# Inverse norms of q and k: one power instruction on GpSimd in place of a VectorE seed and three Newton rounds

## The chip, the cores and the metric

One core of a Trainium2 chip runs the whole program. The metric is the device time of one execution in microseconds (us). The engines are named as in the profile: PE is TensorE, DVE is VectorE, ACT is ScalarE, POOL is GpSimd, SP is SyncE, which only issues DMAs here.

## The reference

Two blocks, each an attention and a mixture of experts that gates it. The change lies in the first attention: 16 sequences of 256 tokens, width 128, 16 heads of 64, causal, with ALiBi and two null keys per head. q and k are divided by their length before the scores:

```python
def _l2norm(t):
    return t / jnp.maximum(jnp.linalg.norm(t, axis=-1, keepdims=True), 1e-12)
...
q = (xn @ w_q).reshape(b, n, HEADS, DIM_HEAD).transpose(0, 2, 1, 3)
k, v = jnp.split(xn @ w_kv, 2, axis=-1)
...
q = _l2norm(q) * q_scale
k = _l2norm(k) * k_scale
sim = jnp.einsum('bhid,bhjd->bhij', q, k) * ATTN_SCALE
# + ALiBi, causal mask, softmax, times v, times w_out
```

Of one sequence that is 256 tokens x 16 heads x 2 (q and k) = 8192 lengths. Tokens lie on the 128 partitions, so they stand in a tile of 128 x 64 numbers.

## The kernel before

The work runs in stages: a start (norms of the input, transposes, the weights of the null keys), then the first attention in 16 steps, one for each sequence, then the first experts (after step 14; step 15 comes behind them), the second attention, the second experts, and the output. All order is written by hand: each engine has its own program, and semaphores join them. Steps 2 to 13 are a loop of six times two steps on PE, ACT and DVE; on POOL steps 2 to 9 are a loop of four times two, and steps 10 to 13 stand one by one since they also scatter rows for the experts.

Inside a step PE goes over the eight pairs of heads (c = 0 to 7): scores of the next pair, transposes of the probabilities, their product with V, and, as `ring_in`, a share of the projections for the sequences one and two ahead. The projections of q and k for sequence b + 2 are evacuated to `raw` by ACT (L1090). POOL squares them (`squares`, L701), DVE sums the squares into `ss` (`sums`, L1223), and at c = 6 DVE makes a first guess of 1/sqrt (`seeds`, L1230 to L1236). At the start of the next step POOL refines it (`normalise`, L711, twelve small operations on 128 x 64 numbers, each of which waits for the one before) and multiplies q and k by it (L716, eight operations on 128 x 512). PE then transposes the result (`("qk", i, 1)` in `RING_USES`, L830), two tiles at c = 1 and the others up to c = 4. Further on in the step POOL does `squares` and `scale_out` (L731), and in steps 10 to 13 six indirect DMAs (`scatter_rows`, L405). `null_scores` on DVE (c = 3) reads the inverse norms too, and waits for the last Newton operation.

Of the kernel before, what the change touches and what calls it, by code (L numbers as in the profile page):

```python
# [14 lines left out]
F32, I32 = mybir.dt.float32, mybir.dt.int32  # L15
ACT, ALU, AX = mybir.ActivationFunctionType, mybir.AluOpType, mybir.AxisListType
# [19 lines left out]
RSQRT_MAGIC = float(0x5F3759DF)  # L36
# [41 lines left out]
def block_kernel(nc, a):  # L78
# [7 lines left out]
    with ctx:  # L86
# [37 lines left out]
        def take(n, rows=P):  # L124
            at[0] += n
            assert at[0] <= ARENA, at[0]
            return arena[0:rows, at[0] - n:at[0]]
# [19 lines left out]
        xa = take(2 * N).rearrange("p (i n) -> p i n", i=2)  # L147
        ss = take(64).rearrange("p (t n) -> p t n", t=2)
        rn = take(64).rearrange("p (t n) -> p t n", t=2)
        nw1, nw2, c15 = take(64), take(64), take(64)  # L150
        xh = take(64).rearrange("p (t n) -> p t n", t=2)
        nkT = take(2 * H)
        snr = take(64)
        nsn = take(128).rearrange("p (i n) -> p i n", i=2)
# [47 lines left out]
            "const_in", "x_in0", "x_in1", "gate_in", "gate1_in", "w_in", "zero_done", "xe_zero", "ones_ready", "c15_ready", "dve_step",  # L202
            "stats_ready", "xn_ready", "xn2_ready", "xn2b_ready", "tok_T", "tok_evac", "tok2_T", "tok2_evac", "logits_full", "mask_ready",
            "rank_full", "rank_evac", "scale_ready", "nk_ready", "nk_full", "nk_evac", "wqT_full", "wqT_evac", "wn_full", "wn_evac", "owner_ready", "slots_ready", "scattered",
            "xa_in0", "xa_in1", "ring_full", "ring_evac", "sq_done", "ss_done", "seed_done", "newton", "qn_done", "seed_step", "pn_scaled",
            "sn_full", "s_full", "scores_seen", "ttr_done", "sn_step", "exp_done", "nsub_done", "pn_done", "den_step", "pt_full",
            "pt_evac", "comb_ready", "comb_seen", "sp_seen", "comb_full", "comb_evac", "recip_out", "recip_in", "o_full", "o_evac", "o_scaled",
            "y_full", "y_evac",
# [479 lines left out]
        def _(pool):  # L688
            pool.memset(zeros, 0.0).then_inc(S["zero_done"], 1)
            pool.memset(ones[:, :], 1.0).then_inc(S["ones_ready"], 1)  # L690
            pool.memset(c15, 1.5).then_inc(S["c15_ready"], 1)
            pool.wait_ge(S["c15_ready"], 1)

            def squares(a_, use, slots=range(NQ)):
# [7 lines left out]

            def normalise(a_):

                pool.wait_ge(S["seed_done"], a_ + 1)
                y, n = rn[:, :, :].rearrange("p t n -> p (t n)"), 0
                x = xh[:, :, :].rearrange("p t n -> p (t n)")
                for _ in range(3):
                    for out, i0, i1, op in ((nw1, y, y, ALU.mult), (nw2, nw1, x, ALU.mult),
                                            (nw1, nw2, c15, ALU.add), (y, y, nw1, ALU.mult)):  # L710
                        pool.tensor_tensor(out, i0, i1, op).then_inc(S["newton"], 1)  # L711
                        n += 1
                        pool.wait_ge(S["newton"], a_ * 12 + n)
                for t in range(2):
                    for k in range(4):
                        pool.tensor_tensor(raw[:, t, 512 * k:512 * k + 512].rearrange("p (h d) -> p h d", d=DH),  # L716
                                           raw[:, t, 512 * k:512 * k + 512].rearrange("p (h d) -> p h d", d=DH),
                                           rn[:, t, 8 * k:8 * k + 8].unsqueeze(2).to_broadcast([P, 8, DH]),
                                           ALU.mult).then_inc(S["qn_done"], 1)
# [497 lines left out]
        def _(v):  # L1217
# [7 lines left out]

            def seeds(a_):

                x, y, half = (m[:, :, :].rearrange("p t n -> p (t n)") for m in (ss, rn, xh))
                v.wait_ge(S["ss_done"], (a_ + 1) * NQ)
                v.tensor_scalar(x, x, 1e-24, None, ALU.max).then_inc(S["seed_step"], 1)  # L1230
                v.wait_ge(S["seed_step"], a_ * 2 + 1)
                v.tensor_scalar(half, x, -0.5, None, ALU.mult)
                v.tensor_scalar(y.bitcast(I32), x.bitcast(I32), 1, None, ALU.logical_shift_right)\
                 .then_inc(S["seed_step"], 1)
                v.wait_ge(S["seed_step"], a_ * 2 + 2)
                v.tensor_scalar(y.bitcast(I32), y.bitcast(I32), -1.0, RSQRT_MAGIC,  # L1236
                                ALU.mult, ALU.add).then_inc(S["seed_done"], 1)


            for h in range(2):  # L1240
# [36 lines left out]
            def null_scores(b, p):  # L1277

                v.wait_ge(S["sn_full"], b + 1)
                v.wait_ge(S["newton"], b * 12 + 12)  # L1280
                for t in range(2):
                    ins = v.tensor_tensor(snr[:, 32 * t:32 * t + 32].rearrange("p (h n) -> p h n", n=2),
                                          MISC[:, 32 * t:32 * t + 32].rearrange("p (h n) -> p h n", n=2),
                                          rn[:, t, 0:H].unsqueeze(2).to_broadcast([P, H, 2]), ALU.mult)
                ins.then_inc(S["sn_step"], 1)
                v.wait_ge(S["sn_step"], b * 3 + 1)
                v.scalar_tensor_tensor(out=nsn[:, p], in0=snr, scalar=-1.0, in1=nbias, op0=ALU.mult,
                                       op1=ALU.subtract).then_inc(S["sn_step"], 1)
                v.wait_ge(S["sn_step"], b * 3 + 2)
                v.tensor_reduce(nmn[:, p], nsn[:, p].rearrange("p (h n) -> p h n", n=2), AX.X, ALU.min).then_inc(S["sn_step"], 1)  # L1290
                v.wait_ge(S["sn_step"], b * 3 + 3)
# [271 lines left out]
```

## Time and profile before

| what | value |
|---|---|
| median of 3 runs | 1235.57 us (1233.18 to 1236.33) |
| the profiled execution's own time | 1235.83 us |
| its span in the profile | 1234.0 us |
| busy: PE, DVE, ACT, POOL | 1005.0, 682.8, 661.0, 611.6 us |
| mean granted clock of PE | 0.918 of full speed |
| one attention step (between two equal places of neighbouring steps) | 39.8 or 41.4 us |

The span is the time from the first to the last instruction that the profile holds; the execution's own time is 1.83 us longer. A share of busy time is a mean over stages: what a change to a step is worth is read inside the step.

### The profile page before, as it was taken

How to read it: one execution, taken by the hardware profiler on the slowest of the kernel's cores; microseconds unless marked ns; L12 is line 12 of the kernel's file. 1: busy time of each engine (PE TensorE's matmuls, PEld its weight loads, DVE VectorE, ACT ScalarE, POOL GpSimd, SP SyncE). 2: the span in 40 equal slices, each digit the busy share in tenths (PEclk: the TensorE clock that was granted, in tenths of full speed). 3: DMA queues.
4: the chain of work that ended last, by engine and by line, in shares of the span. 5: the costliest groups of instructions: out<-in, count | busy, mean ns of one | idle time of the engine just before them, and what ended most of it. 6: DMA issues, size and time to landing. Idle time of an engine off the chain costs nothing.

```text
span 1234.0 us, 23519 instructions
## 1 busy us (share of the span) xinstructions
PE 1005.0 (81%) x6705; PEld 742.0 (60%) x6705; DVE 682.8 (55%) x2576; ACT 661.0 (54%) x1935; POOL 611.6 (50%) x720
## 2 busy tenths in 40 slices
PE   0798999999999999999999899924759299998310
PEld 0555566666666666566666699723758289998300
DVE  6748767667766676667667322516465112222653
ACT  4646766766677666675677455522324044544510
POOL 0455756576647565686688300374067800000775
PEclk9989999999999999999999999965579699999665
DMA  8300110111011101120112677260013357775132
GB/s 281 118 1 5 40 40 6 36 40 39 5 35 39 40 5 34 40 52 18 43 44 50 176 226 234 74 153 9 12 61 103 123 148 225 233 228 154 52 81 72
DMA packets 94860, 104.15 MB, mean 84 GB/s; under 512 B 9888, under 2 KB 81216, under 8 KB 94528
## 3 DMA queue, kind: packets, MB, share of 16 engines
q1 hardware_dynamic: 88640, 90.75, 26.3%
q0 software_dynamic: 6144, 12.60, 3.5%
q8 instruction: 22, 0.36, 0.1%
q14 instruction: 54, 0.44, 0.1%
HBM read 77.23 MB, written 21.89 MB: 80 GB/s over the span
## 4 chain that ended last, share of the span: by engine, by line
PE 56%; POOL 17%; issue 10%; DVE 8%; ACT 5%; DMA 3%; POOLq 0%; SPq 0%; DVEq 0%; ACTq 0%
PE bank L824 11%; PE bank L494 8%; PE bank L483 8%; PE bank L840 7%; POOL expert_rows L405 6%; PE bank L867 5%; POOL arena L413 5%; PE bank L855 4%; PE bank L830 4%; PE bank L892 4%; ACT arena L1106 2%; POOL XN L413 2%; DVE arena L1301 1%; POOL arena L711 1%; POOL arena L701 1%
## 5 line engine op out<-in xcount | busy, mean ns | idle before, releaser
L1106 ACT ACTIVATE arena<-arena 128x128 f32<-128x128 f32 (+1 forms) x512 | 226.9, 446 | 106.8 <-DVE arena L1301 106.6
L1301 DVE CUSTOM_DVE_ANT_0 arena<-bank,arena 128x128 f32<-128x128 f32 (+1 forms) x512 | 183.1, 413 | 143.8 <-PE bank L840 130.4
L701 POOL TENSOR_TENSOR arena<-arena 128x512 f32<-128x512 f32 x128 | 132.2, 1042 | 190.5 <-ACT arena L1090 178.4
L824 PE MATMUL bank<-arena 128*128 128x512 f32 x384 | 207.5, 630 | 4.8 <-ACT arena L1095 2.5
L413 POOL DMA_INDIRECT arena<-expert_out,slots x64 | 65.6, 1025 | 169.8 <-DMA expert_out<-arena 150.6
L1310 DVE COPY arena<-bank 128x384 f32<-128x384 f32 x256 | 130.2, 550 | 26.3 <-PE bank L855 25.7
L523 ACT ACTIVATE arena<-bank,arena 128x256 f32<-128x256 f32 x248 | 96.9, 475 | 85.4 <-PE bank L483 85.2
L405 POOL DMA_INDIRECT expert_rows<-XN,slots x96 | 93.8, 977 | 76.2 <-DVE slots L380 48.0
L1090 ACT ACTIVATE arena<-bank 128x512 f32<-128x512 f32 x192 | 112.9, 588 | 33.7 <-PE bank L824 33.6
L716 POOL TENSOR_TENSOR arena<-arena 128x512 f32<-128x512 f32 x128 | 130.3, 1052 | 1.3
L543 DVE TENSOR_TENSOR arena<-bank,arena 128x256 f32<-128x256 f32 x62 | 26.3, 425 | 183.8 <-PE bank L494 180.7
L840 PE MATMUL bank<-arena 64*128 64x128 f32 (+1 forms) x1024 | 119.3, 352 | 9.5 <-DVE arena L1301 8.9
L494 PEld LDWEIGHTS bank<-arena 128*128 128x128 f32 x992 | 120.2, 192 | 6.0 <-ACT arena L523 2.9
L855 PEld LDWEIGHTS bank<-const,arena 128*128 128x128 f32 x768 | 90.6, 141 | 55.1 <-issue 55.0
L494 PE MATMUL bank<-arena 128*128 128x128 f32 x992 | 120.9, 275 | 2.1 <-ACT arena L523 2.1
L483 PE MATMUL bank<-arena 128*128 128x256 f32 x496 | 120.4, 387 | 0.2 <-DVE arena L535 0.2
L867 PE MATMUL bank<-arena 128*64 128x256 f32 (+1 forms) x1024 | 111.5, 339 | 1.7 <-DVE arena L1310 1.2
L840 PEld LDWEIGHTS bank<-arena 64*128 64x128 f32 x1024 | 67.5, 187 | 64.4 <-issue 40.6
L855 PE MATMUL bank<-const,arena 128*128 128x128 f32 x768 | 105.3, 273 | 0.0
L867 PEld LDWEIGHTS bank<-arena 128*64 128x64 f32 x1024 | 62.2, 136 | 62.7 <-issue 39.9
L483 PEld LDWEIGHTS bank<-arena 128*128 128x128 f32 x496 | 91.3, 194 | 11.2 <-DVE arena L535 1.0
L1106 ACT ACTIVATION_READ_ACCUMULATOR arena<-arena 128x1 f32 x512 | 97.5, 190 | 0.0
(217 smaller groups left out, 1542.2 us busy)
## 6 DMA issues: line engine op xcount, KB each, us to landing
arena<-in_wp SPq DMA_DIRECT2D x62, 514.0 KB, 3.3
arena<-recip_rows SPq DMA_DIRECT2D x32, 512.0 KB, 6.8
arena<-expert_rows SPq DMA_DIRECT2D x62, 128.0 KB, 2.8
expert_out<-arena SPq DMA_DIRECT2D x62, 128.0 KB, 3.2
expert_rows<-arena SPq DMA_DIRECT2D x1, 4992.0 KB, 26.0
arena<-in_b SPq DMA_DIRECT2D x62, 64.0 KB, 3.4
arena<-in_alibi SPq DMA_DIRECT2D x1, 2048.0 KB, 10.2
arena<-RA SPq DMA_DIRECT2D x16, 128.0 KB, 2.1
```

Source lines behind the costliest of these rows:

```text
L405: pool.indirect_dma_start(xe[:, :], bass.IndirectOffsetOnAxis(ap=slots[:, k, i:i + 1], axis=0), XN[:, i, :], None, bounds_check=NBLK1 * BL ...
L413: pool.indirect_dma_start((GA[:, k, i, :] if layer else XN[:, i, :]), None, ye[0:rows, :], bass.IndirectOffsetOnAxis(ap=slots[:, k, i:i + ...
L483: mm = pe.matmul(HB[2 * (q % 2) + c // 2][:, (c % 2) * BLK:(c % 2 + 1) * BLK], wb[:, q, c * P:(c + 1) * P], xbT[:, q % 2, :], start=True, ...
L494: mm = pe.matmul(YB[p][:, t * D:(t + 1) * D], hT[:, p, c * BLK + t * P:c * BLK + (t + 1) * P], wb[:, q, DFF + c * D:DFF + (c + 1) * D], st ...
L701: pool.tensor_tensor(sq[:, i % 2], r, r, ALU.mult).then_inc(S["sq_done"], 1)
L716: pool.tensor_tensor(raw[:, t, 512 * k:512 * k + 512].rearrange("p (h d) -> p h d", d=DH), raw[:, t, 512 * k:512 * k + 512].rearrange("p ( ...
L824: mm = pe.matmul(RING[bnk][:, :], xa[:, p, t * P:(t + 1) * P], wqkv[:, 512 * k:512 * k + 512], start=True, stop=True)
L840: mm = pe.matmul(SBANK[k][:, P * t:P * t + n], qT[r:r + 64, p, c, t * P:(t + 1) * P], kT[r:r + 64, p, c, 0:n], start=True, stop=True)
L855: mm = pe.transpose(TBANK[k][:, P * j:P * j + P], SPb[:, c % 2, 384 * k + P * j:384 * k + P * j + P], ident)
L867: mm = pe.matmul(OB[64 * k:64 * k + 64, N * (c % 2) + P * j:N * (c % 2) + N], Vt[:, p, j, DH * h:DH * h + DH], PTb[:, c % 2, 384 * k + N * ...
L1106: ins = act.activation(w, w, ACT.Exp, bias=nm[:, p, 16 * t + h:16 * t + h + 1], scale=-1.0, accum_out=den[:, p, 16 * t + h:16 * t + h + 1])
L1301: ins = v.tensor_tensor_reduce(out=SPb[:, c % 2, 384 * k + P * t:384 * k + P * t + n], in0=SBANK[k][:, P * t:P * t + n], in1=alibi[:, h, N ...
```

## The change

POOL computes the inverse norms with one `tensor_tensor` whose operation is a power: the floored sum of squares to the power -0.5, the exponent coming from a tile of -0.5. DVE keeps only the floor at 1e-24. The tiles `nw1`, `nw2`, `c15` and `xh` go, `mhalf` comes; the semaphore `newton`, which counted twelve a step, becomes `inv_norm`, which counts one.

```diff
             def normalise(a_):
                 pool.wait_ge(S["seed_done"], a_ + 1)
-                y, n = rn[:, :, :].rearrange("p t n -> p (t n)"), 0
-                x = xh[:, :, :].rearrange("p t n -> p (t n)")
-                for _ in range(3):
-                    for out, i0, i1, op in ((nw1, y, y, ALU.mult), (nw2, nw1, x, ALU.mult),
-                                            (nw1, nw2, c15, ALU.add), (y, y, nw1, ALU.mult)):
-                        pool.tensor_tensor(out, i0, i1, op).then_inc(S["newton"], 1)
-                        n += 1
-                        pool.wait_ge(S["newton"], a_ * 12 + n)
+                x, y = (m[:, :, :].rearrange("p t n -> p (t n)") for m in (ss, rn))
+                pool.tensor_tensor(y, x, mhalf, ALU.pow).then_inc(S["inv_norm"], 1)
+                pool.wait_ge(S["inv_norm"], a_ + 1)
...
             def seeds(a_):
                 v.wait_ge(S["ss_done"], (a_ + 1) * NQ)
-                v.tensor_scalar(x, x, 1e-24, None, ALU.max).then_inc(S["seed_step"], 1)
-                v.wait_ge(S["seed_step"], a_ * 2 + 1)
-                v.tensor_scalar(half, x, -0.5, None, ALU.mult)
-                v.tensor_scalar(y.bitcast(I32), x.bitcast(I32), 1, None, ALU.logical_shift_right)\
-                 .then_inc(S["seed_step"], 1)
-                v.wait_ge(S["seed_step"], a_ * 2 + 2)
-                v.tensor_scalar(y.bitcast(I32), y.bitcast(I32), -1.0, RSQRT_MAGIC,
-                                ALU.mult, ALU.add).then_inc(S["seed_done"], 1)
+                v.tensor_scalar(x, x, 1e-24, None, ALU.max).then_inc(S["seed_done"], 1)
...
             def null_scores(b, p):
-                v.wait_ge(S["newton"], b * 12 + 12)
+                v.wait_ge(S["inv_norm"], b + 1)
```

On POOL, this is the start: `squares(0)`, `normalise(0)` and the first two squares of the next sequence, in the kernel before.

```order
L701 TENSOR_TENSOR arena<-arena 128x512 [waits ss_done,ring_evac] x6
L711 TENSOR_TENSOR arena<-arena 128x64 [waits seed_done]
L711 TENSOR_TENSOR arena<-arena 128x64 [waits newton] x11
L716 TENSOR_TENSOR arena<-arena 128x512 [waits newton]
L716 TENSOR_TENSOR arena<-arena 128x512 x7
L701 TENSOR_TENSOR arena<-arena 128x512 [waits ring_evac] x2
```

The same place on POOL with the change; a line of the program is a few lower there (L700 for L701), and L707 is the power, L711 the multiplication that was L716.

```order
L700 TENSOR_TENSOR arena<-arena 128x512 [waits ss_done,ring_evac] x6
L707 TENSOR_TENSOR arena<-arena 128x64 [waits seed_done]
L711 TENSOR_TENSOR arena<-arena 128x512 [waits inv_norm]
L711 TENSOR_TENSOR arena<-arena 128x512 x7
L700 TENSOR_TENSOR arena<-arena 128x512 [waits ring_evac] x2
```

Twelve instructions that wait for each other have become one, and nothing else moved on POOL.

On DVE, this is c = 6 in a step of the loop before: the sums of the last two squares, the evacuations of two transposes, the seed, and then the row maxima of the next pair.

```order
L1223 TENSOR_REDUCE arena<-arena 128x8 [waits sq_done] x2
L1310 COPY arena<-bank 128x384 [waits pt_full] x2
L1230 TENSOR_SCALAR arena<-arena 128x64 [waits ss_done]
L1232 TENSOR_SCALAR arena<-arena 128x64 [waits seed_step]
L1233 TENSOR_SCALAR arena<-arena 128x64
L1236 TENSOR_SCALAR arena<-arena 128x64 [waits seed_step]
L1301 ISA arena<-bank,arena 128x128 [waits s_full]
```

And the same place on DVE with the change.

```order
L1218 TENSOR_REDUCE arena<-arena 128x8 [waits sq_done] x2
L1298 COPY arena<-bank 128x384 [waits pt_full] x2
L1225 TENSOR_SCALAR arena<-arena 128x64 [waits ss_done]
L1289 ISA arena<-bank,arena 128x128 [waits s_full]
L1289 ISA arena 128x1
```

Three of the four small operations are gone; the row maxima stand directly behind the floor. The programs of PE, ACT and SP are the same as before.

## Rows read from the trace of the kernel before

**Rows 1.** The page: busy time by engine, and the chain's shares by engine
```profile
PE 1005.0 (81%) x6705; PEld 742.0 (60%) x6705; DVE 682.8 (55%) x2576; ACT 661.0 (54%) x1935; POOL 611.6 (50%) x720
...
PE 56%; POOL 17%; issue 10%; DVE 8%; ACT 5%; DMA 3%; POOLq 0%; SPq 0%; DVEq 0%; ACTq 0%
```

**Rows 2.** Windows, step 3: busy us (x instructions) by engine, granted clock, DMA
```profile
206.00:247.00 41.00, 40.84 (x287) 26.31 (x287) 28.95 (x110) 27.47 (x89) 25.20 (x33) 1.00 0.14 31
```

**Rows 3.** Lines L711 and L716 of POOL: duration ns min/median/max; PE waiting for L716
```profile
L711 POOL TENSOR_TENSOR arena<-arena x192: 292/318/360, 55.3 to 662.1; 128x64 f32<-128x64 f32 x192
...
L716 POOL TENSOR_TENSOR arena<-arena x128: 1034/1040/1426, 60.0 to 669.5; 128x512 f32<-128x512 f32 x128
...
  PE bank L830: 1.6, 4
```

**Rows 4.** Timeline of POOL, step 3: start, us, line [idle before <-releaser]
```profile
206.98 4.61 POOL L711 TENSOR_TENSOR arena<-arena 128x64 f32<-128x64 f32 x12 [3.72 <-DVE arena L1236]
211.67 8.10 POOL L716 TENSOR_TENSOR arena<-arena 128x512 f32<-128x512 f32 x8
220.44 1.04 POOL L701 TENSOR_TENSOR arena<-arena 128x512 f32<-128x512 f32 x1 [0.67 <-ACT arena L1090]
```

**Rows 5.** Timeline of PE, step 3
```profile
215.79 0.87 PE L867 MATMUL bank<-arena 128*64 128x256 f32 x8
216.59 1.09 PE L830 MATMUL bank<-const,arena 128*128 128x128 f32 x8
217.53 0.82 PE L855 MATMUL bank<-const,arena 128*128 128x128 f32 x6
```

**Rows 6.** Timeline of DVE, step 3
```profile
222.46 0.68 DVE L1223 TENSOR_REDUCE arena<-arena 128x8 f32<-128x512 f32 x1
...
245.98 0.18 DVE L1230 TENSOR_SCALAR arena<-arena 128x64 f32<-128x64 f32 x1
246.53 0.19 DVE L1236 TENSOR_SCALAR arena<-arena 128x64 int32<-128x64 int32 x1
247.18 0.35 DVE L1301 CUSTOM_DVE_ANT_0 arena<-bank,arena 128x128 f32<-128x128 f32 x1 [0.45 <-PE bank L840]
```

**Rows 7.** Timeline of POOL, start of step 11
```profile
535.11 0.97 POOL L405 DMA_INDIRECT expert_rows<-XN,slots  x1 [0.31 <-issue]
536.10 4.65 POOL L711 TENSOR_TENSOR arena<-arena 128x64 f32<-128x64 f32 x12
540.83 8.05 POOL L716 TENSOR_TENSOR arena<-arena 128x512 f32<-128x512 f32 x8
```

**Rows 8.** Timeline of PE, steps 11, 13 and 14
```profile
540.93 0.87 PE L867 MATMUL bank<-arena 128*64 128x256 f32 x8
...
543.42 0.82 PE L855 MATMUL bank<-const,arena 128*128 128x128 f32 x6
...
622.95 0.87 PE L867 MATMUL bank<-arena 128*64 128x256 f32 x8
...
625.19 0.82 PE L855 MATMUL bank<-const,arena 128*128 128x128 f32 x6
...
662.88 0.87 PE L867 MATMUL bank<-arena 128*64 128x256 f32 x8
...
665.19 0.82 PE L855 MATMUL bank<-const,arena 128*128 128x128 f32 x6
```

**Rows 9.** Timeline of all engines, the start
```profile
55.26 4.67 POOL L711 TENSOR_TENSOR arena<-arena 128x64 f32<-128x64 f32 x12 [1.59 <-DVE arena L1236]
...
66.77 1.27 ACT L1095 ACTIVATE arena<-bank,small 128x512 f32<-128x512 f32 x2 [0.16 <-PE bank L830]
...
68.76 0.63 PE L830 MATMUL bank<-const,arena 128*128 128x128 f32 x4 [0.56 <-POOL arena L716]
```

**Rows 10.** Timeline of DVE, the start and step 0
```profile
63.44 0.42 DVE L1268 TENSOR_TENSOR RS_<-bank,small 128x256 f32<-128x256 f32 x1 [4.22 <-PE bank L780]
...
97.14 1.22 DVE L329 TENSOR_TENSOR RS_<-RS_ 128x256 f32<-128x256 f32 x1
```

More of the change, by code:

```diff
@@ L149, in block_kernel @@
         rn = take(64).rearrange("p (t n) -> p t n", t=2)
-        nw1, nw2, c15 = take(64), take(64), take(64)
-        xh = take(64).rearrange("p (t n) -> p t n", t=2)
+        mhalf = take(64)
         nkT = take(2 * H)
@@ L204, in block_kernel @@
             "rank_full", "rank_evac", "scale_ready", "nk_ready", "nk_full", "nk_evac", "wqT_full", "wqT_evac", "wn_full", "wn_evac", "owner_ready", "slots_ready", "scattered",
-            "xa_in0", "xa_in1", "ring_full", "ring_evac", "sq_done", "ss_done", "seed_done", "newton", "qn_done", "seed_step", "pn_scaled",
+            "xa_in0", "xa_in1", "ring_full", "ring_evac", "sq_done", "ss_done", "seed_done", "inv_norm", "qn_done", "pn_scaled",
             "sn_full", "s_full", "scores_seen", "ttr_done", "sn_step", "exp_done", "nsub_done", "pn_done", "den_step", "pt_full",
@@ L690, in _ @@
             pool.memset(ones[:, :], 1.0).then_inc(S["ones_ready"], 1)
-            pool.memset(c15, 1.5).then_inc(S["c15_ready"], 1)
+            pool.memset(mhalf, -0.5).then_inc(S["c15_ready"], 1)
             pool.wait_ge(S["c15_ready"], 1)
@@ L1226, in seeds @@
             def seeds(a_):
-                x, y, half = (m[:, :, :].rearrange("p t n -> p (t n)") for m in (ss, rn, xh))
+                x = ss[:, :, :].rearrange("p t n -> p (t n)")
                 v.wait_ge(S["ss_done"], (a_ + 1) * NQ)
-                v.tensor_scalar(x, x, 1e-24, None, ALU.max).then_inc(S["seed_step"], 1)
-                v.wait_ge(S["seed_step"], a_ * 2 + 1)
-                v.tensor_scalar(half, x, -0.5, None, ALU.mult)
-                v.tensor_scalar(y.bitcast(I32), x.bitcast(I32), 1, None, ALU.logical_shift_right)\
-                 .then_inc(S["seed_step"], 1)
-                v.wait_ge(S["seed_step"], a_ * 2 + 2)
-                v.tensor_scalar(y.bitcast(I32), y.bitcast(I32), -1.0, RSQRT_MAGIC,
-                                ALU.mult, ALU.add).then_inc(S["seed_done"], 1)
+                v.tensor_scalar(x, x, 1e-24, None, ALU.max).then_inc(S["seed_done"], 1)
             for h in range(2):
```

## The prediction

> **What bounds the kernel now.** I read the page first. PE is busy for 1005 of 1234 us, and the chain of work that ended last runs over PE for 56% and over POOL for 17% [rows 1]. The 17% look as if POOL held the program up, but the chain only says which work came last, not by how much. So I read the windows next, by attention steps: in step 3 PE is busy for 40.84 of 41 us at the full granted clock (1.00, its upper level of 2.4 GHz), while DVE, ACT and POOL are busy for 25 to 29 us [rows 2]. In a step like this nothing that POOL gives back can be passed on, because PE has no gap to close. What is left is to find the places where PE did wait for `normalise`. The list of who waited for L716 puts them at 1.6 us in 4 waits over the whole run [rows 3]. The gain looked for is near that number and far from POOL's own saving.
>
> **The change part by part.** POOL: twelve operations of 0.318 us [rows 3], one after another, go. From the first of them to the first L716 it takes 211.67 - 206.98 = 4.69 us [rows 4], so one costs 4.69/12 = 0.39 us, of which about 0.07 us is the wait between two. In their place stands one power of d us and one such wait. Against before, the multiplications L716 move by s = d + 0.07 - 4.69, which is d - 4.6. With d under 4.6 they come earlier.
>
> The trace has no power, so d has to be bounded. From below: a multiplication of the same shape takes 0.32 us [rows 3]. From above: each further simple operation on a row of 64 numbers costs at POOL's own rate. The rate is (1.040 - 0.318)/(512 - 64) = 1.61 ns for one number of a row, and 1.61 x 64 = 0.10 us for one pass, with 0.318 - 0.103 = 0.21 us of fixed cost [rows 3]. A power is a logarithm, a product and an exponential, and I estimate some 12 to 40 such passes: 0.21 + 12 x 0.10 = 1.4 us to 0.21 + 40 x 0.10 = 4.2 us. Break-even at 4.6 us would be 43 passes. I take d = 1.5 us, the low end, since a routine that works in registers need not load and store at every pass; both ends (0.32 and 4.2) lie below 4.6. A routine that isn't of this kind is the second rival.
>
> Here a rule speaks against the change. By the Trainium skill, GPSIMD Engine Reference, section Performance pitfalls for Q7 kernels, a chain of dependent fp32 operations costs 4 cycles per element for each link unless the code is unrolled. With the 1.2 GHz of that page and 64 elements a row, one link would be 0.21 us by an estimate, and 22 links would reach the break-even. The trace neither shows nor excludes it: its multiplications have one link each. That is part of why the second rival is not small.
>
> DVE: three of four small operations at the end of a step go. From the start of the first to the end of the last is 246.72 - 245.98 = 0.74 us, of which 0.18 stays, so 0.56 us a step [rows 6]. On DVE itself this is worth nothing: right behind it DVE waits 0.45 us for PE's scores [rows 6]; this wait grows. For POOL it means that the floor is done 0.56 us sooner, and in the plain steps POOL waits for just that (3.72 us idle, ended by L1236) [rows 4], so there L716 moves by s - 0.56.
>
> Which of PE's waits go? In a plain step, none. The second L716 ends at 211.67 + 2 x 1.02 = 213.7, and PE comes to its two transposes at 216.59, 0.80 us behind the start of the work before [rows 4, 5]; POOL is some 3 us early already. There are 11 plain steps (0 to 10) and they give 0.
>
> Steps 11 to 14 are different: POOL comes from the scatter of the step before, starts L711 the moment the last indirect DMA is issued (535.11 + 0.97 is 536.08, L711 starts at 536.10), and is late [rows 7]. I measure the lateness by the distance from PE's L867 to its L855, between which the two transposes lie: 217.53 - 215.79 = 1.74 us in the plain step [rows 5]; 543.42 - 540.93 = 2.49 in step 11, 625.19 - 622.95 = 2.24 in step 13, 665.19 - 662.88 = 2.31 in step 14 [rows 8]. That is 0.75 + 0.50 + 0.57 = 1.82 us. In step 12 PE is held up by the end of DVE's loop ahead of the transposes and doesn't wait for POOL. To win all of it, L716 must come at least 0.75 us sooner, which holds for every d below 3.9. This makes the sum flat in d: it doesn't matter whether the power takes 0.4 or 3.5 us.
>
> At the start PE waits for the last L716 until 68.76. Without that wait it would be held by ACT, which empties the bank that it needs at 66.77 + 1.27 = 68.04 [rows 9], so it starts about 68.1 and gains 0.66 us. Behind it everything up to step 0 hangs on PE and ACT, so I let it count in full.
>
> The sum: 0.66 + 1.82 = 2.48 us, and 0 from the plain steps. On the profiled execution that is 1235.83 - 2.5 = 1233.3; this execution lies 0.26 above the median of the runs shown, so against 1235.57 it is **1233.1 us**. About 0.3% (3.7 us) is what a measurement of this kernel tells from no change, so this counts as no change: 12 instructions out of a dependent chain, 16 times, over 60 us of engine time, and almost all of it off the path.
>
> **The rivals.** (1) *DVE gains from a quieter POOL.* In step 0 DVE sets the end, with the routing work in it. There one `tensor_tensor` of 128x256 takes 1.22 us at 97.14, while another of this shape took 0.42 us at 63.44 [rows 10]; at the slow one POOL was in its L716. If POOL's multiplications have moved away from it, 0.8 us come back, and some such pieces later in step 0 may add about as much: 2.5 + 1.5 = 4.0, so 1231.6 us. For it: the 3.1 us by which L716 moves are enough for part of it. Against it: with d = 1.5 L716 still covers 97.14, and it covers other work instead. By the Trainium skill, GPSIMD Engine Reference, section Specifications, POOL's SBUF interfaces are shared with VectorE, with contention where a DVE instruction has two SBUF inputs; the row agrees (two inputs in SBUF, 1.22 against 0.42 us).
>
> (2) *The power is long.* Above d = 4.6 the same waits grow. At the start the cost is s - 0.56, and in steps 11, 13 and 14 it is s each. In the plain steps a cover holds first: the first square waits 0.67 us for ACT, and from its end (221.48) to DVE's sum of it (222.46) there are 0.98 us [rows 4, 6], together 1.65 us, and 0.56 from the shorter seed. So these steps cost from s = 2.2 on, that is d = 6.8, where DVE starts to wait inside its row maxima, and PE for them. For d = 5.5 (s = 0.9): 0.3 + 2.7 = 3.0 us, 1238.6. For d = 7 (s = 2.4): 1.8 + 7.2 + 12 x 0.2 = 11.4 us, 1247. For d = 10 (s = 5.4): 4.8 + 16.2 + 12 x 3.2 = 59 us, 1295. It is slower by over 0.3% from about d = 5.7. For it: no row of a power exists, and a routine that takes the numbers one after the other in place of all partitions at once would be far out here. Against it: 43 passes are a lot.
>
> (3) *The saving is passed on in each step*, as POOL's 17% of the chain suggest: 16 x 3.1 = 50 us, 1186 us. PE's 40.84 of 41 us speak against it; I keep it for the case that I misread the cover.
>
> **How the numbers follow.** My forecast, d under 3.9 and nothing else: 0.48, with a range of its own from 1232 to 1235. Rival 1: 0.20. Power between 3.9 and 6.8 us: 0.12 (1233 to 1246, about half of it within 0.3%). Power above 6.8: 0.17. Rival 3: 0.03. The range leaves out rival 3 and the long power, together 0.20: from 1229.5 (rival 1 with 2 us to spare) to 1245. Faster by over 0.3%: 0.20 + 0.03 = 0.23. Within: 0.48 + 0.06 = 0.54. Slower: 0.06 + 0.17 = 0.23.
>
> **What would show it.** The power's own row: its duration is d, and below 3.9 us the sum holds. The distance from L867 to L855 in steps 11, 13 and 14 should be 1.7 us as in a plain step, and PE's wait for the multiplications gone. The last transpose at the start should follow ACT and not POOL. In plain steps PE should stay at 40.8 of 41 us, and POOL's idle time ahead of its first square should grow from 0.67 to about 4 us. DVE's wait for PE behind the floor should grow from 0.45 to about 1.0 us. The forecast is wrong if d is above 4.6 us, or if the loop on DVE, now shorter, changes where DVE's own pauses fall; that would show as a changed step period of 39.8 and 41.4 us.

## The result

The changed kernel takes 1293.09 us (median of 8 runs, 1290.29 to 1298.44), the kernel before beside it 1236.09 us. The ratio is 1.0468, with a 95% interval of 1.0447 to 1.0489: slower by 57 us. The profiled execution took 1292.25 us, with a span of 1290.4 us.

The page of the kernel after, the two lines that answer to [rows 1], and the chain's shares by line:

```profile
PE 1026.2 (80%) x6705; PEld 757.5 (59%) x6705; DVE 663.9 (51%) x2528; ACT 667.1 (52%) x1935; POOL 719.0 (56%) x544
...
PE 47%; POOL 29%; DVE 9%; issue 9%; ACT 2%; DMA 2%; POOLq 0%; SPq 0%; DVEq 0%; ACTq 0%
POOL arena L707 13%; PE bank L493 8%; PE bank L482 8%; PE bank L819 8%; POOL expert_rows L404 6%; PE bank L825 5%; PE bank L835 5%; POOL arena L412 5%; PE bank L850 4%; PE bank L862 3%; POOL arena L711 3%; PE bank L887 2%; POOL XN L412 2%; DVE arena L1289 2%; POOL arena L700 1%
```

POOL has 176 instructions fewer and is busy for 107 us more. The power, L707, is now the line with the largest share of the chain. Its own row, and PE's waits for the multiplications behind it (L711 now), which answer to [rows 3]:

```profile
L707 POOL TENSOR_TENSOR arena<-arena x16: 10548/10551/10617, 55.3 to 707.3; 128x64 f32<-128x64 f32 x16
...
  PE bank L825: 50.7, 28
```

One power of 128x64 takes 10.55 us; twelve Newton operations with their waits took 4.69. PE's waits go from 1.6 us in 4 to 50.7 us in 28. A plain step on POOL (compare [rows 4]) and on PE (compare [rows 5]), in the timeline of the kernel after:

```profile
265.94 10.55 POOL L707 TENSOR_TENSOR arena<-arena 128x64 f32<-128x64 f32 x1 [3.16 <-DVE arena L1225]
276.57 8.05 POOL L711 TENSOR_TENSOR arena<-arena 128x512 f32<-128x512 f32 x8
...
275.31 0.87 PE L862 MATMUL bank<-arena 128*64 128x256 f32 x8
277.67 0.66 PE L825 MATMUL bank<-const,arena 128*128 128x128 f32 x4 [1.49 <-POOL arena L711]
278.67 0.66 PE L825 MATMUL bank<-const,arena 128*128 128x128 f32 x4 [0.34 <-POOL arena L711]
279.16 0.82 PE L850 MATMUL bank<-const,arena 128*128 128x128 f32 x6
```

PE's L862 to L850 now takes 3.85 us in place of 1.74. In step 11, behind the scatter (compare [rows 7, 8]), PE waits 6.11 us at once, and the two transposes and the work behind them take longer too:

```profile
564.93 10.62 POOL L707 TENSOR_TENSOR arena<-arena 128x64 f32<-128x64 f32 x1
575.63 8.05 POOL L711 TENSOR_TENSOR arena<-arena 128x512 f32<-128x512 f32 x8
...
576.73 2.12 PE L825 MATMUL bank<-const,arena 128*128 128x128 f32 x8 [6.11 <-POOL arena L711]
578.64 1.49 PE L850 MATMUL bank<-const,arena 128*128 128x128 f32 x6
```

The windows give the reason (columns as in [rows 2]; the number before the DMA share is the granted clock). Eight transposes took 1.09 us in a plain step before and take 2.12 here:

```profile
266.00:307.50 41.50, 39.65 (x276) 25.51 (x276) 26.80 (x102) 27.77 (x89) 31.62 (x22) 1.00 0.14 29
317.00:328.00 11.00, 9.17 (x56) 5.93 (x54) 4.70 (x20) 6.22 (x18) 10.09 (x10) 0.84 0.46 97
564.90:612.00 47.10, 40.96 (x274) 26.70 (x272) 26.70 (x101) 27.76 (x89) 37.59 (x28) 0.93 0.14 32
```

The first is a plain step at full clock. The second lies in a plain step whose wait was followed by a lower clock (0.84 over the window), and the third is a scattered step (0.93 over all of it). A mean between two levels means a stretch at the lower one, 1.2 GHz. In steps 2 to 10 PE waits nine times for about 1.5 us (1.48 to 1.54), and behind three of these waits (at 191.4, 317.7 and 444.3) the granted clock fell. The three steps took 43.21 us, the others 41.55 to 41.76, most of them 41.55, so a fall costs 1.66 us. Which waits are followed by one no run here explains.

I mark each step by the start of its null-score product on PE (L846 before, L841 after; at c = 3), and use the time between marks throughout. In us of the profiled executions, "rest" being the time from the last mark to the end of the span:

| kernel | start | steps 0, 1 | steps 2 to 10 | steps 11 to 14 | rest |
|---|---|---|---|---|---|
| before | 83.9 | 65.4 | 364.9 | 158.2 | 561.5 |
| after | 89.5 | 74.4 | 379.2 | 186.5 | 560.8 |
| short | 83.1 | 65.9 | 364.5 | 155.5 | 561.7 |
| half | 84.2 | 65.7 | 358.4 | 160.1 | 559.0 |
| cols48 | 87.0 | 66.6 | 358.4 | 176.3 | 557.3 |
| stretch | 91.0 | 75.5 | 383.5 | 186.2 | 560.5 |
| split | 89.3 | 74.1 | 385.9 | 188.6 | 559.8 |
| two_rounds | 83.4 | 66.3 | 365.5 | 157.1 | 559.8 |
| lean3 | 83.8 | 65.3 | 358.4 | 158.6 | 560.5 |
| lean2 | 82.9 | 67.2 | 358.4 | 155.5 | 558.7 |

The loss is 5.6 at the start, 9.0 in steps 0 and 1, 14.3 in steps 2 to 10 and 28.3 in steps 11 to 14; the rest lies between 557.3 and 561.7 us in the kernels of the table, without a cause in the change, so of a whole run's time some 4 us are not to be read from the steps. The other rows are the experiments.

### The profile page after: what moved, and what is told of

It is laid out like the page before. It is cut to its first block, busy times and chain, and to the rows that moved or that the text cites. A ratio compares the mean times of both kernels' runs of the same rounds, so it can differ in the third digit from the quotient of the medians.

```text
span 1290.4 us, 23175 instructions
## 1 busy us (share of the span) xinstructions
PE 1026.2 (80%) x6705; PEld 757.5 (59%) x6705; DVE 663.9 (51%) x2528; ACT 667.1 (52%) x1935; POOL 719.0 (56%) x544
## 4 chain that ended last, share of the span: by engine, by line
PE 47%; POOL 29%; DVE 9%; issue 9%; ACT 2%; DMA 2%; POOLq 0%; SPq 0%; DVEq 0%; ACTq 0%
POOL arena L707 13%; PE bank L493 8%; PE bank L482 8%; PE bank L819 8%; POOL expert_rows L404 6%; PE bank L825 5%; PE bank L835 5%; POOL arena L412 5%; PE bank L850 4%; PE bank L862 3%; POOL arena L711 3%; PE bank L887 2%; POOL XN L412 2%; DVE arena L1289 2%; POOL arena L700 1%
## 5 line engine op out<-in xcount | busy, mean ns | idle before, releaser
L700 POOL TENSOR_TENSOR arena<-arena 128x512 f32<-128x512 f32 x128 | 132.2, 1043 | 162.1 <-ACT arena L1085 144.2
L819 PE MATMUL bank<-arena 128*128 128x512 f32 x384 | 211.8, 642 | 1.3 <-DMA arena<-RA 1.3
L707 POOL TENSOR_TENSOR arena<-arena 128x64 f32<-128x64 f32 x16 | 169.1, 10566 | 37.5 <-DVE arena L1225 37.4
L1298 DVE COPY arena<-bank 128x384 f32<-128x384 f32 x256 | 131.0, 550 | 82.6 <-PE bank L850 81.1
L825 PE MATMUL bank<-const,arena 128*128 128x128 f32 x512 | 89.7, 304 | 53.5 <-POOL arena L711 50.7
L711 POOL TENSOR_TENSOR arena<-arena 128x512 f32<-128x512 f32 x128 | 129.0, 1045 | 1.3
L850 PEld LDWEIGHTS bank<-const,arena 128*128 128x128 f32 x768 | 95.3, 146 | 55.1 <-issue 55.0
L493 PEld LDWEIGHTS bank<-arena 128*128 128x128 f32 x992 | 120.2, 192 | 5.1 <-ACT arena L522 2.0
L862 PE MATMUL bank<-arena 128*64 128x256 f32 (+1 forms) x1024 | 111.5, 339 | 1.2 <-DVE arena L1298 1.2
L825 PEld LDWEIGHTS bank<-const,arena 128*128 128x128 f32 x512 | 63.3, 156 | 81.3 <-POOL arena L711 42.4
L850 PE MATMUL bank<-const,arena 128*128 128x128 f32 x768 | 110.9, 283 | 0.0
```

The source lines that it names most:

```text
L493: mm = pe.matmul(YB[p][:, t * D:(t + 1) * D], hT[:, p, c * BLK + t * P:c * BLK + (t + 1) * P], wb[:, q, DFF + c * D:DFF + (c + 1) * D], st ...
L707: pool.tensor_tensor(y, x, mhalf, ALU.pow).then_inc(S["inv_norm"], 1)
L819: mm = pe.matmul(RING[bnk][:, :], xa[:, p, t * P:(t + 1) * P], wqkv[:, 512 * k:512 * k + 512], start=True, stop=True)
L825: mm = pe.transpose(RING[bnk][:, P * c:P * c + P], raw[:, t, 512 * k + P * c:512 * k + P * c + P], ident)
L850: mm = pe.transpose(TBANK[k][:, P * j:P * j + P], SPb[:, c % 2, 384 * k + P * j:384 * k + P * j + P], ident)
```

## The experiments

The theory after the result: the loss is the duration of the power and nothing else, and the sum behind it holds. The rival: other parts of the change (the way a power uses the memory, DVE's shorter program) cost or give time too.

**short: the power replaced by a multiplication.**

```diff
-                pool.tensor_tensor(y, x, mhalf, ALU.pow).then_inc(S["inv_norm"], 1)
+                pool.tensor_tensor(y, x, mhalf, ALU.mult).then_inc(S["inv_norm"], 1)
```

> The changed kernel with the power replaced by a multiplication of the same shape, so the inverse norms are left out and only the time is read. It takes the duration of the one operation from 10.55 us to 0.32 us and leaves everything else. Theory (only the duration of the power was mis-sized, the sum behind it holds): 2.5 us under the kernel before, 1233.6 us, ratio 0.998; PE no longer waits for the multiplications, and the distance L862 to L850 in steps 11, 13 and 14 is 1.74 us. Rival (a quieter POOL gives DVE time back in step 0): 4 us or more under before, 1232 us or less. Rival (some other part of the change costs time, such as the shorter program of DVE): not under the kernel before.

Measured: 1231.56 us, ratio 0.9968 (0.9954 to 0.9982). That is 3.8 us under before. By the number the rival of a quieter POOL has it (1232 us or less), but the table shows that neither sum is the right one. The start gave 0.8. Steps 11 to 14 gave 2.7, of which 2.0 are in step 12 (41.82 us before, 39.82 here), where I had expected nothing, and only 0.7 in steps 11, 13 and 14. And in steps 2 to 10 the periods of 39.8 and 41.4 us in turn became 40.49 us in every step: something that cost 1.6 us in every second step is gone, and something new costs 0.67 in each. The new cost is in DVE's timeline. In short, where L707 is over at once, the multiplications lie over DVE's small operations at the end of a step:

```profile
288.21 8.05 POOL L711 TENSOR_TENSOR arena<-arena 128x512 f32<-128x512 f32 x8
...
292.34 0.97 DVE L1310 TENSOR_TENSOR arena<-arena 128x32 f32<-128x32 f32 x1
293.73 1.58 DVE L1315 TENSOR_TENSOR arena<-arena 128x32 f32<-128x32 f32 x2
```

In half (below), where a power of 5.43 us lies there and the multiplications come later:

```profile
330.89 0.19 DVE L1311 TENSOR_TENSOR arena<-arena 128x32 f32<-128x32 f32 x1
331.50 0.29 DVE L1316 TENSOR_TENSOR arena<-arena 128x32 f32<-128x32 f32 x2
```

The same three operations take 2.55 us in the one and 0.48 in the other. A multiplication of 128x512 on POOL slows DVE's two-input operations, a power does not. The operation of the prediction's first rival shows the same. In the changed kernel it lies under a power, which runs there from 94.01 to 104.56:

```profile
101.91 0.42 DVE L328 TENSOR_TENSOR RS_<-RS_ 128x256 f32<-128x256 f32 x1
```

It takes 0.42 us in short too, where POOL does nothing at that time, 0.55 in stretch (below) under small multiplications of 128x64, and 1.22 in before and in each other kernel where a multiplication of 128x512 lies over it. The row of 0.42 us that the prediction compared with (63.44 in before) didn't show this: POOL was in L716 there as well, but that operation reads one of its inputs from a bank and not from the arena.

**stretch: the Newton rounds with 15 more ordinary operations behind them.**

```diff
+                for i in range(15):
+                    pool.tensor_tensor(nw2, nw1, x, ALU.mult).then_inc(S["newton"], 1)
+                    n += 1
+                    pool.wait_ge(S["newton"], a_ * 27 + n)
```

> The kernel before with 15 more dependent small multiplications behind the Newton rounds, 27 in all at 0.39 us, which is 10.5 us from the first to the multiplications L716, as long as the power with its wait (10.63 us). No power is in it. Theory (the loss is duration alone, whatever makes it): as slow as the changed kernel or slightly slower, since the seed on DVE stays 0.56 us longer: 1291 to 1299 us, ratio 1.045 to 1.051. Rival (a power also disturbs DVE or the program of POOL beyond its own duration): clearly faster than the changed kernel, under 1285 us.

Measured: 1300.74 us, ratio 1.0531 (1.0511 to 1.0551), 2 us above the upper end and 8 above the changed kernel. No power is in it, and the table's columns are within 0.3 us of the changed kernel's, or up to 4.3 us more. A plain step without a low clock takes 42.2 to 42.4 us against 41.55. Where no pause of DVE falls into it, PE waits 2.15 us for the multiplications in place of 1.49, since DVE's longer seed (0.56 us) keeps POOL waiting. So the loss is duration. The rival, that a power disturbs more than an ordinary chain does, falls.

**cols48 and half: the power on fewer columns.**

```diff
-                pool.tensor_tensor(y, x, mhalf, ALU.pow).then_inc(S["inv_norm"], 1)
+                pool.tensor_tensor(y[:, 0:48], x[:, 0:48], mhalf[:, 0:48], ALU.pow).then_inc(S["inv_norm"], 1)
```

(0:32 in half; the tile of the inverse norms is filled with 0.5 at the start.)

> The changed kernel with the power on 48 of the 64 columns; the other 16 inverse norms are left out (they hold a constant). If the power's time goes by columns it takes about 7.95 us, so the multiplications come s = 3.35 us later than before in a scattered step and 2.8 us later in a plain one. Theory A (in a plain step the cover is the 3.3 us by which POOL is ahead of PE's transposes): plain steps cost nothing, the start 2.8 us, the four late steps about 12 us: 1251 us, ratio 1.012. Theory B, that of the prediction (the cover is 1.65 us, of ACT's and DVE's slack behind the multiplications): each plain step costs 1.15 us more, 12 of them: 1264 us, ratio 1.023.

> The changed kernel with the power on 32 of the 64 columns; the other half of the inverse norms is left out. By columns the power takes 5.4 us, s = 0.8 us. Both theories: no plain step costs anything, start 0.3 us, late steps 0.8 us each: 1236.1 + 0.3 + 2.4 to 3.2 = 1239 us, ratio 1.002. If the power's time is mostly fixed and not by columns: near the changed kernel, 1285 us or more.

Measured: cols48 1249.22 us, ratio 1.0109 (1.0087 to 1.0131); half 1230.71 us, ratio 0.9964 (0.9947 to 0.9981). The powers took 8.02 and 5.43 us. cols48 settles the price of a plain step for theory A: with the multiplications 2.85 us later than before against PE's transposes, all of steps 2 to 10 take 39.82 us, as fast as any here. Its loss is at the start (3.1) and in steps 11 to 14 (18.1, where I expected 12); that the total came out 2 us from the expected 1251 is luck, since steps 2 to 10 gave back 6.5. PE comes to its transposes with no wait:

```profile
220.07 0.87 PE L863 MATMUL bank<-arena 128*64 128x256 f32 x8
220.88 1.09 PE L826 MATMUL bank<-const,arena 128*128 128x128 f32 x8
```

But the wait that theory B is about is there as well. DVE waits for POOL's first square in each of the nine steps, 9.4 us in all and at most 1.13 at once, which is the 1.15 that I had computed. DVE in the same step:

```profile
227.89 0.69 DVE L1219 TENSOR_REDUCE arena<-arena 128x8 f32<-128x512 f32 x1 [0.84 <-POOL arena L701]
228.49 1.01 DVE L1299 COPY arena<-bank 128x384 f32<-128x384 f32 x2
230.70 0.35 DVE L1290 CUSTOM_DVE_ANT_0 arena<-bank,arena 128x128 f32<-128x128 f32 x1 [1.20 <-PE bank L836]
```

Behind the late sum DVE still waits 1.20 us for PE's scores. Its delay is taken out of that wait and does not reach PE. The cover of 1.65 us was read rightly, but it ends at DVE, and DVE's own idle time lies between it and PE.

half missed its expectation by 8 us, to the good side: a power that is longer than the Newton rounds, and a kernel that is faster than before. Steps 11, 13 and 14 cost 0.86, 1.11 and 0.91 us more, as expected for s = 0.83, but step 12 gave back 0.97 and steps 2 to 10 gave 6.5. That is one effect of short without the other: the slow second steps have gone, and no plain step pays anything new.

**probe: powers of several sizes in POOL's idle time at the start.**

```diff
+            for w in (1, 8, 16, 32, 64):
+                lk(pool.tensor_tensor(ntmp[:, 0:w], nw1[:, 0:w], nw2[:, 0:w], ALU.pow))
+            lk(pool.tensor_tensor(ntmp[:, 0:16], snr[:, 0:16], snr[:, 0:16], ALU.pow))
+            lk(pool.tensor_tensor(ntmp[0:16, 0:16], nw1[0:16, 0:16], nw2[0:16, 0:16], ALU.pow))
```

> The kernel before with seven powers of several widths in POOL's idle time at the start (1, 8, 16, 32 and 64 columns on 128 partitions with base 2 and exponent -0.5; 16 columns with base 1 and exponent 1; 16 columns on 16 partitions). Theory (one pass of a routine for each column of a row, all partitions at once): 0.2 us fixed and 0.162 us a column: 0.4, 1.5, 2.8, 5.4, 10.55 us; the values of base and exponent change nothing (2.8 us), nor does the number of partitions (2.8 us). Rival (the routine goes element by element inside a core's 16 partitions and stops early for easy values): under 1 us for base 1 and exponent 1. Rival (a cost of the first call): the first power is 5 us or more longer than this line.

Measured, in the groups by line and shape of POOL's first 30 us (L728 is the row of widths, L729 has base 1 and exponent 1, L730 has 16 partitions):

```profile
L728 POOL TENSOR_TENSOR arena<-arena 128x64 f32<-128x64 f32 x1 | 10.6, 10599 | 0.1
L728 POOL TENSOR_TENSOR arena<-arena 128x32 f32<-128x32 f32 x1 | 5.4, 5428 | 0.1
L728 POOL TENSOR_TENSOR arena<-arena 128x16 f32<-128x16 f32 x1 | 2.9, 2900 | 0.1
L729 POOL TENSOR_TENSOR arena<-arena 128x16 f32<-128x16 f32 x1 | 2.9, 2894 | 0.1
L730 POOL TENSOR_TENSOR arena<-arena 16x16 f32<-16x16 f32 x1 | 2.9, 2891 | 0.1
L728 POOL TENSOR_TENSOR arena<-arena 128x8 f32<-128x8 f32 x1 | 1.6, 1650 | 0.1
L728 POOL TENSOR_TENSOR arena<-arena 128x1 f32<-128x1 f32 x1 | 0.6, 574 | 0.1
```

From 16 to 64 columns a column costs (10.599 - 2.900)/48 = 0.160 us, and 0.3 to 0.4 us are fixed. The other pair of values and the smaller number of partitions change nothing, and the first power (the 128x1) has no surcharge. So the cost goes by the number of elements in a row: 160 ns for each (the real values in the changed kernel give the same 10.55 us sixteen times), against 1.61 ns for a multiplication.

**split: two powers of 32 columns, each with its four multiplications.**

```diff
                 for t in range(2):
+                    pool.tensor_tensor(rn[:, t], ss[:, t], mhalf[:, 0:32], ALU.pow).then_inc(S["inv_norm"], 1)
+                    pool.wait_ge(S["inv_norm"], a_ * 2 + t + 1)
```

> The changed kernel with the power cut in two, 32 columns for the first token tile, its four multiplications, then 32 columns for the second and its four. It computes everything. The first four multiplications then come at s = 0.8 us, and PE doesn't need the others before c = 2 and later; but POOL's first square still comes about 5.4 us later than before. Theory A (only PE's transposes matter): late steps cost 0.8 us each, plain ones nothing: 1239 us. Theory B (once PE isn't late, the cover behind the multiplications, 1.65 us, comes up, and DVE waits for the sums): plain steps cost 3 to 4 us each: 1270 to 1280 us. A time between says how much of it each holds.

Measured: 1298.11 us, ratio 1.0509 (1.0486 to 1.0531), worse than either theory, and 5 us worse than the undivided power. The waits of the run are of another kind (total us, times, longest):

```profile
DVE arena L1218 <- POOL arena L700: 76.8, 30, 7.4
...
PE bank L862 <- DVE arena L1298: 33.1, 15, 3.4
```

DVE stands at the sum L1218 until POOL's square is done, behind it the evacuation of the transposes (L1298) is late, and PE waits for that. In steps 2 to 10 DVE waits 35.7 us for the squares, some 4 us a step, and PE 18.5 us for L1298, some 2 a step: DVE's own idle time takes up about half. So both limits are real. PE's transposes have 3.3 us of cover. Behind the multiplications, 1.65 us and then DVE's idle time come first: the 1.1 us too many of cols48 cost nothing, the 4 of split do. Theory B named the right place, which starts to cost later than I said, and its price for split, 3 to 4 us a step, was not far off (385.9 us for nine steps against 358.4, 3.1 each, with five falls of the clock in them); its total of 1270 to 1280 us left out what is lost elsewhere.

**two_rounds: the kernel before with eight Newton operations in place of twelve.**

```diff
-                for _ in range(3):
+                for _ in range(2):
```

> The kernel before with two Newton rounds in place of three: eight dependent operations, s = -1.56 us, the whole computation kept with a slightly coarser inverse norm. Theory (PE's waits of 0.75, 0.50, 0.57 and 0.66 us go when the multiplications come 0.75 us sooner, and nothing else is to be had): 2.5 us under the kernel before, 1233.6 us, the same as with the power left out. Rival (gain in proportion to what is removed): 16 x 1.56 = 25 us, 1211 us. Rival (nothing): 1236 us.

Measured: 1235.34 us, ratio 1.0003 (0.9988 to 1.0017): nothing. The start gave 0.5 us and the late steps 1.1, and steps 0 and 1 took 0.9 back. In step 0's end POOL's multiplications, now sooner, lie over DVE's small operations:

```profile
131.36 0.76 DVE L1322 TENSOR_TENSOR arena<-arena 128x32 f32<-128x32 f32 x1
132.54 1.58 DVE L1327 TENSOR_TENSOR arena<-arena 128x32 f32<-128x32 f32 x2
```

In the kernel before these took, at the same place, 0.19 and 0.30 us:

```profile
132.44 0.19 DVE L1322 TENSOR_TENSOR arena<-arena 128x32 f32<-128x32 f32 x1
133.05 0.30 DVE L1327 TENSOR_TENSOR arena<-arena 128x32 f32<-128x32 f32 x2
```

So my 2.5 us were not to be had from sooner multiplications alone: they run into DVE.

**pad, pad1, pad2, lean3, lean2, lean3pad: DVE's pause at the end of its loop.** These are on the 1.6 us of every second step. pad, pad1 and pad2 are half with three, one and two dummy operations a step on DVE:

```diff
+                for i_ in range(3):
+                    v.tensor_scalar(pad[:, 64 * i_:64 * i_ + 64], mhalf, -0.5, None, ALU.mult).then_inc(S["seed_step"], 1)
+                v.wait_ge(S["seed_step"], a_ * 3 + 3)
```

lean3 keeps Newton and shortens DVE's seed to two operations; one more goes to POOL:

```diff
+                pool.tensor_tensor(y.bitcast(I32), magic.bitcast(I32), y.bitcast(I32), ALU.subtract).then_inc(S["newton"], 1)
...
-                v.tensor_scalar(x, x, 1e-24, None, ALU.max).then_inc(S["seed_step"], 1)
-                v.wait_ge(S["seed_step"], a_ * 2 + 1)
-                v.tensor_scalar(half, x, -0.5, None, ALU.mult)
+                v.tensor_scalar(half, x, 1e-24, -0.5, ALU.max, ALU.mult)
                 v.tensor_scalar(y.bitcast(I32), x.bitcast(I32), 1, None, ALU.logical_shift_right)\
-                 .then_inc(S["seed_step"], 1)
-                v.wait_ge(S["seed_step"], a_ * 2 + 2)
-                v.tensor_scalar(y.bitcast(I32), y.bitcast(I32), -1.0, RSQRT_MAGIC,
-                                ALU.mult, ALU.add).then_inc(S["seed_done"], 1)
+                 .then_inc(S["seed_done"], 1)
```

> The kernel with the power on 32 columns (half of the inverse norms left out, as in the run called half) and three dummy operations of 128x64 put back on DVE behind the floor, with a wait behind them. Theory (the longer steps of 41.44 us, every second one before, come from DVE's pause at the end of its loop, and this goes with the length of DVE's loop): the periods become 39.8 and 41.4 us again, 1230.7 + 6 x 1.6 = 1240 us, ratio 1.004. Rival (the pause comes from something else, such as POOL's many waits, and three operations change nothing): 39.8 us in each plain step, 1231 us, ratio 0.996.

> The kernel before with the Newton rounds kept and the seed cut to two operations on DVE (floor and half in one, then the shift); the subtraction from the magic number goes to POOL as an integer operation. It computes everything. 13 dependent operations on POOL, 5.1 us, near the 5.43 us of half, and DVE's loop is shorter by four operations (before: eight, then six fewer in the changed kernel). Theory (DVE's shorter loop gives the 1.6 us of every second step back, and multiplications that come no sooner than before stay clear of DVE's tail): all plain steps 39.8 us, 1231 us, ratio 0.996. Rival (only the exact length of the changed kernel's loop helps): 1236 us.

> As lean3 with two Newton rounds in place of three: nine dependent operations on POOL, 3.5 us. Theory: plain steps 39.8 us as in lean3, and PE's waits in steps 11, 13 and 14 and at the start gone, 2.5 us less than before there: 1226 to 1229 us, ratio 0.993. Rival (the sooner multiplications lie over DVE's small operations at the end of a step, as with the power left out, where each step took 40.5 us): 1231 to 1233 us.

> As pad (power on 32 columns, half of the inverse norms left out) with one dummy operation and its wait on DVE in place of three. DVE's loop over two steps has 283 instructions by the program's listing; 281 had no pause (half), 286 had it (pad), but 287 had none (lean3). Theory (the pause goes with the length alone): no clean answer is possible, since 286 has it and 287 has not; then 283 should be without. Rival (it goes with the place where the loop or its end falls, whatever the length): either.

> As pad with two dummy operations: 285 instructions in the loop, as many as lean2, which had no pause. Theory (length alone): no pause, plain steps 39.8 us throughout. Rival: every second step 41.4 us.

> lean3 with two dummy operations and a wait put back on DVE: 289 instructions in the loop, between lean3 (287, no pause) and the kernel before (293, pause). The whole computation is kept. Theory (a longer loop brings the pause back): every second step 41.4 us, about 1236 us. Rival: 39.8 us in each, about 1228 us.

Measured: pad 1237.84 us, ratio 1.0015 (1.0002 to 1.0028); lean3 1228.30 us, 0.9936 (0.9916 to 0.9956); lean2 1227.02 us, 0.9927 (0.9906 to 0.9948); and from one execution each, beside 1234.60 for before, pad1 1232.06, pad2 1238.48, lean3pad 1234.93 us; of these three I use the periods alone. The periods of steps 2 to 10 are clean: every step 39.82 us in half, pad1, lean3 and lean2, and every second one about 41.4 to 41.8 us (one of 42.9) in pad2, pad, lean3pad, two_rounds and before.

The counts of instructions in the expectations are not those of the program. Counted in the traces over two steps, with the waits and the register and branch instructions of DVE's sequencer, the loop has 307 instructions in half and in the changed kernel (306 in split), 309 in pad1, lean3 and lean2; 313 in pad2, 314 in pad, 315 in lean3pad, 316 in two_rounds, 317 in the kernel before. Those with up to 309 have no pause, those from 313 on have it. So the expectations of lean3 and of pad hold in their periods (both times came out 2 to 3 us lower than expected). The expectation of pad2 missed: by the theory as I wrote it there should have been no pause. With the right count, made afterwards, pad2 is longer than lean2 and "length alone" fits all the runs. The loop's start and end shift along with its length, so the runs don't separate the length from the place at which it ends.

What comes and goes with the pause is in the DMA queues. Queue 14 carries instructions. Its row in the page of before, then in that of lean3:

```profile
q14 instruction: 54, 0.44, 0.1%
```

```profile
q14 instruction: 30, 0.24, 0.1%
```

28 to 30 packets in each kernel without the pause, 53 to 55 in each with it. The times of the packets in the trace tie them to the loop. Before has five in each pass over two steps (after the first; at 248.85, 252.74, 255.16, 268.9 and 296.6 us, and the same again 81.3 us later), and lean3 has none between 223.4 and 523.8. The second of the five starts as DVE comes to its loop's end: at 334.03 us in the pass whose pause the next lines show. Here is DVE at the end of its loop, first in before, then in lean3:

```profile
333.86 0.28 DVE L1338 COPY RS_<-bank 128x128 f32 x1
336.09 0.35 DVE L1301 CUSTOM_DVE_ANT_0 arena<-bank,arena 128x128 f32<-128x128 f32 x1 [1.95 <-issue]
```

```profile
331.95 0.28 DVE L1337 COPY RS_<-bank 128x128 f32 x1
332.15 0.33 DVE L1300 CUSTOM_DVE_ANT_0 arena<-bank,arena 128x128 f32<-128x128 f32 x1
```

So with the longer loop code is fetched again on each pass, and DVE stands for 1.6 to 3.1 us, of which a step feels about 1.6 (2.0 in step 12). That DVE stands because of the fetch is the reading of these times; no run holds the one fixed and changes the other. The Trainium skill (Runtime: NRT & Kernel Launch, section Instruction fetch mechanics) says that an engine such as this holds two blocks of 256 instructions, filled in order, and that a taken branch whose target is outside them waits for a fetch. The runs agree with it as far as they go: by that rule a loop of 307 to 317 instructions lies in two blocks or in three depending on where it starts, and the packets nearly double between 309 and 313.

lean2 has the lowest time here, 0.7% under before, though its interval overlaps that of lean3. The multiplications come 1.2 us sooner than before in a late step, which is enough for PE's waits in steps 11 to 14 (155.5 us, as in short), and late enough to keep clear of most of DVE's tail in the plain steps (39.82 us each). It pays 1.8 us in steps 0 and 1. Its inverse norms are a little coarser, with two Newton rounds; lean3 keeps all three.

## Why the prediction was wrong

- **What bounds the kernel, and where PE waits for normalise: right.** PE was the bound in plain steps, and the start and the late steps were where POOL's lateness showed; the start gave 0.5 to 1.1 us in two_rounds, short and lean2 for the 0.66 of the sum.
- **The cost of the power: the failing step.** "I take d = 1.5 us", with both ends (0.32 and 4.2) below the break-even. It measured 10.55 us, seven times my value and two and a half times my upper bound. The upper bound was my guess of 40 passes at the rate of a multiplication, and nothing in the trace carried it. The measured 160 ns an element is 100 passes. With it the sign of s turned, from 3.1 us sooner to 5.95 later, and the forecast gain of 2.5 us became a loss of 57. The rule of the Trainium skill that I set against it (GPSIMD Engine Reference, section Performance pitfalls for Q7 kernels: 4 cycles per element for each dependent link) pointed the right way; at 0.21 us a link, an estimate from that page, the power is as long as some 49 links. Whether the routine is such a chain no run shows.
- **The break-even at d = 4.6 for late steps: right as far as it was met.** half, with 5.43 and s = 0.83, cost 0.86 to 1.11 us in each of steps 11, 13 and 14. cols48, with 8.02 and s = 3.4, cost 4.6 to 5.6 there, more than s, as the clock fell behind each of these waits too.
- **The cover of a plain step: right in the text, wrong in the rival's price.** I read some 3 us of lead on PE's transposes. It is 3.3: the fifth matmul of the transposes, the first to need the second product, starts at 217.09, and that product ends at 213.76. Then I priced the plain steps by the 1.65 us behind the multiplications, as if PE waited whenever DVE did. cols48 shows DVE's wait and none of PE: DVE's idle time takes it up. The changed kernel goes by the 3.3 us: s - 0.56 - 3.3 = 2.1 us, and the stretch from L862 to L850 grew by 3.85 - 1.74 = 2.11. The period grew by 41.55 - 39.82 = 1.73, the rest having been caught up in the step.
- **The rival "the power is long": the right mechanism, with two errors that offset each other in part.** For d = 10.55 its line gives 5.4 + 17.9 + 45 = 68 us, measured 57. The start fits (5.6). The plain steps cost less than it says. Steps 11 to 14 cost 28.3 and not 3 s = 17.9, since step 12, which I counted as a plain one, pays 5.7 (and 5.6 in stretch, where DVE's pause is still there), and since PE's clock falls behind each long wait, which I had not priced: steps 11, 13 and 14 pay 7.2 to 7.7 each for s = 5.95. That the rival's 1295 us for d = 10 lies so near the measured 1293 is luck. Its 0.17 was too little for a duration that no row bounded.
- **"This makes the sum flat in d": wrong.** short (0.32 us) and half (5.43) end within 1 us of each other, but by different sums: short loses 0.67 us a step to contention and gains in the late steps, half the other way round, and two_rounds gains nothing. Multiplications that come sooner were not free. The lateness of 1.82 us in steps 11, 13 and 14, read from L867 to L855, was also too large: without it the periods of these three steps fall by 0.37, 0.12 and 0.21 us (before against lean2), the rest having been caught up further on.
- **Rival 1, DVE gains from a quieter POOL: the mechanism exists, and on balance had the other sign.** The slow operation at 97.14 was contention: 0.42 us in short and in the changed kernel, where no multiplication of 128x512 lies over it. But a sooner L716 covers DVE's operations at a step's end instead, and there it costs more than it gives.
- **DVE's seed "worth nothing": wrong.** The operations themselves were hidden as I said. Taking 10 instructions out of the loop ended the pause at its end, worth 6.5 us over steps 2 to 10 (before against half) and about 2 in step 12. The prediction named the pause as a risk without pricing it. In the changed kernel this gain is there, beneath the 20.8 us by which its steps 2 to 10 are slower than those of half.

## What to carry to other kernels

One instruction in place of twelve says nothing of time when its operation has no row: bound it from above by what would have to be true for it to be slow, and measure it alone before it goes on a path (seven powers in idle time settled it in one run). Count the cover of a step from where the waiting engine really comes to the result, and follow a delay through the idle time of each engine on its way before giving it a price. And count the instructions of a loop: on an engine whose loop end is near the path, a few more or less can be worth more than what they do.

## What the runs showed of the hardware

- A power on GpSimd takes 0.160 us for each element of a row, the same for two pairs of values and for 16 and 128 partitions, and 0.3 to 0.4 us more. A power of 10.55 us doesn't slow VectorE's two-input operations; a multiplication of 128x512 does (0.97 against 0.19 us for 128x32, 1.22 against 0.42 for 128x256).
- With a VectorE loop of 306 to 309 instructions the instruction queue 14 had 28 to 30 packets, with one of 313 to 317 it had 53 to 55, and VectorE a pause of 1.6 to 3.1 us at the end of each pass.
- Of nine waits of TensorE of 1.5 us in steps 2 to 10 of the changed kernel three were followed by a lower granted clock (0.84 over 11 us), at 1.66 us each time. In each of steps 11 to 14 it fell, in the changed kernel with waits of some 6 us and in cols48 with waits of 3.4 to 3.6 us.
